# A ranking tower with nine one-hot tables: the last three tiles in an order written out piece by piece, the last first layer open in four banks

**Trace summary.** One profiled execution on the slowest core, in us unless ns is written; L12 is line 12 of the kernel. 1 busy time (PEld: TensorE's weight loads), 2 busy tenths in 40 slices (PEclk: granted clock), 3 DMA queues, 4 the chain that ended last, 5 costly groups with the idle time before them and its releaser, 6 DMA issues.

```text
span 412.9 us, 14002 instructions
## 1 busy us (share of the span) xinstructions
PE 368.3 (89%) x6241; PEld 336.2 (81%) x6241; DVE 228.1 (55%) x311; ACT 178.4 (43%) x512; POOL 271.1 (66%) x288
## 2 busy tenths in 40 slices
PE   0847867886999999999999999999999999988896
PEld 0846766785899989999899989998999989876786
DVE  3856765484736684658556774668466763221220
ACT  2316532344235453546253723454354625653332
POOL 5777777777777777777777777777777777500000
PEclk9995998798999999999999999999999999999669
DMA  7759944332333332432335233333253222100000
GB/s 192 186 138 240 265 106 117 79 85 65 81 89 80 84 80 71 110 86 71 81 90 106 71 81 84 86 82 91 67 104 88 72 53 61 46 3 2 2 2 1
DMA packets 24571, 36.08 MB, mean 87 GB/s; under 512 B 6908, under 2 KB 18300, under 8 KB 24512
## 3 DMA queue, kind: packets, MB, share of 16 engines
q1 hardware_dynamic: 15552, 16.82, 17.7%
q0 software_dynamic: 8960, 18.37, 17.2%
HBM read 35.16 MB, written 0.01 MB: 85 GB/s over the span
## 4 chain that ended last, share of the span: by engine, by line
PE 68%; POOL 19%; issue 6%; ACT 3%; DMA 2%; DVE 1%
POOL rows_in L407 19%; PE pick_ps L446 13%; PE pick_ps L448 12%; PE mlp_ps L511 10%; PE gram_ps L465 8%; PE turn_ps L429 7%; PE mlp_ps L522 7%; PE mlp_ps L507 4%; PE mlp_ps L492 3%; PE mlp_ps L480 3%; ACT pairs_row L565 2%; PE mlp_ps L533 2%; DMA rows_in<-tbl,ids_sb 1%; DMA ids_sb<-ids 1%; ACT vecs L698 1%
## 5 line engine op out<-in xcount | busy, mean ns | idle before, releaser
L407 POOL DMA_INDIRECT rows_in<-tbl,ids_sb x280 | 270.3, 965 | 86.9 <-issue 82.6
L593 DVE TENSOR_TENSOR hots<-id_rows,row_of 125x1024 fp32r<-125x1024 int32 (+1 forms) x149 | 172.6, 1173 | 110.7 <-PE pick_ps L448 106.2
L446 PE MATMUL pick_ps<-hots,tab_hi 125*128 125x256 f32 x570 | 168.6, 325 | 17.8 <-DVE hots L593 17.5
L448 PE MATMUL pick_ps<-hots,tab_lo 125*128 125x256 f32 x570 | 150.3, 292 | 0.0
L446 PEld LDWEIGHTS pick_ps<-hots,tab_hi 125*128 125x128 f32 x570 | 114.3, 201 | 20.8 <-issue 18.7
L448 PEld LDWEIGHTS pick_ps<-hots,tab_lo 125*128 125x128 f32 x570 | 114.7, 201 | 0.9
L698 ACT COPY vecs<-turn_ps 128x128 f32<-128x128 f32 (+3 forms) x154 | 64.3, 510 | 58.6 <-PE turn_ps L429 58.2
L429 PE MATMUL turn_ps<-ident,rows_in 128*128 128x128 f32 x296 | 51.8, 295 | 18.3 <-DMA rows_in<-tbl,ids_sb 13.2
L465 PEld LDWEIGHTS gram_ps<-vecs 128*26 128x26 f32 x4096 | 44.1, 104 | 12.0 <-issue 2.6
L465 PE MATMUL gram_ps<-vecs 128*26 128x26 f32 x4096 | 52.6, 192 | 1.4 <-ACT vecs L711 1.1
L429 PEld LDWEIGHTS turn_ps<-ident,rows_in 128*128 128x128 f32 x296 | 33.4, 146 | 22.1 <-DMA rows_in<-tbl,ids_sb 14.7
(11 more groups left out here) (34 smaller groups left out, 155.2 us busy)
## 6 DMA issues: line engine op xcount, KB each, us to landing
id_rows<-id_columns SPq DMA_DIRECT2D x31, 256.0 KB
rows_in<-tbl,ids_sb POOLq DMA_INDIRECT x280
vecs<-tbl SPq DMA_DIRECT2D x3, 448.0 KB
rows_in<-dense SPq DMA_DIRECT2D x16, 64.0 KB
id_rows<-id_columns SPq DMA_DIRECT2D x6, 128.0 KB
w_pairs<-W_top SPq DMA_DIRECT2D x3, 234.0 KB
w_pairs<-tbl SPq DMA_DIRECT2D x1, 560.0 KB
hidden<-tbl SPq DMA_DIRECT2D x1, 560.0 KB
```

The source lines that it names most:

```text
L407: nc.gpsimd.indirect_dma_start(rows_in[:, k % E_RING, i, :], None, tables[f], bass.IndirectOffsetOnAxis(ap=ids_sb[:, t * F + f:t * F + f + ...
L446: nc.tensor.matmul(out, tab_hi[0:KR, chunk_at[i] + c, :], hots[0:KR, a % HOT_RING, k, :], start=(c == 0), stop=False)
L448: mm = nc.tensor.matmul(out, tab_lo[0:KR, chunk_at[i] + c, :], hots[0:KR, a % HOT_RING, k, :], start=False, stop=(c == chunks[i] - 1))
L593: nc.vector.tensor_tensor(hots[0:KR, a % HOT_RING, 0:w, :], id_rows[0:KR, u % ID_RING, at:at + WIDE].unsqueeze(1).to_broadcast([KR, w, WIDE]),
```

**Old kernel.**

| | us |
|---|---|
| median of 3 executions | 414.75 |
| lowest, highest | 413.96, 466.55 |
| the profiled execution's time | 414.79 |
| its span | 412.9 |
| TensorE busy (matmuls) | 368.3 |
| VectorE busy | 228.1 |
| ScalarE busy | 178.4 |
| GpSimd busy | 271.1 |
| mean granted clock of TensorE | 0.954 |

**Computes.**

```python
B, F, D = (2048, 26, 128)
e = jnp.stack([tbl_f[ids[:, f]] for f in range(26)], axis=1)      # tables of 1,000 to 125,000 rows
sd = jnp.einsum('bfd,bd->bf', e, dense)
ss = jnp.einsum('bfd,bgd->bfg', e, e)
pairs = ss[:, iu, ju]                                             # i < j: 325 of them
h = jnp.concatenate([dense, sd, pairs, dense], axis=1)            # 607 columns
h = jnp.maximum(h @ W_top1 + b_top1, 0.0)                         # 607 x 512
h = jnp.maximum(h @ W_top2 + b_top2, 0.0)                         # 512 x 256
y = h @ W_top3                                                    # 256 x 1
```

**Change tried.** Three things change, all from tile 13 on. The order of the pieces behind the bursts of tiles 13, 14 and 15 is written out by hand in `ending()`: tile 13's three first gaps hold two picks each and its last gap nearly everything else up to tile 14's products, tile 15's four bursts have nothing between them, and tile 14's (group 7's) layers 1 and 2 stand ahead of tile 15's products. The last tile's first layer (`wide1`) runs in the four PSUM banks of picks and products, all four open at once: the dense part first, then one chunk of pairs at a time as it comes. Its `rows` are two fills of 12 and 14 features, with each fill's copies split between VectorE and ScalarE, and its three chunks of pairs go to three banks. In these tiles VectorE copies the products out before it does the pieces of that gap, not after.

```diff
@@ -160,28 +160,80 @@
     for i in range(HOT_TABLES[1], NH):
         after[0, 1 + 2 * (i - HOT_TABLES[1])] += [("table", i, 0)]
     after[2, 0] += [("w1_add", 0, 0)]
-    for g, e in enumerate(g_last[:-1]):
+    G = len(GROUPS)
+    LAST = TILES - 1
+    assert GROUPS[-3:] == [2, 1, 1]
+    for g, e in enumerate(g_last[:G - 3]):
 
         after[e + 1, 0] += rows_of(g)[:2]
         after[e + 1, 1] += rows_of(g)[2:]
         after[e + 1, 2] += pairs_of(g)[:1]
         after[e + 1, 3] += pairs_of(g)[1:]
 
+        if g == G - 4:
+            break
         layers = layer1_of(g) + layer2_of(g) + layer3_of(g)
         start, end = BURSTS * (e + 2), BURSTS * (g_last[g + 1] + 1) + 2
         for n, part in enumerate(layers):
-            t, i = divmod(start + (end - start) * n // len(layers), BURSTS)
-            if t < TILES:
-                after[t, i].append(part)
-            else:
-                late[part[0]].append(part)
-    g = len(GROUPS) - 1
-    before[TILES] = (mixed(late["layer1"], rows_of(g)) + mixed(late["layer2"], pairs_of(g))
-                     + mixed(late["layer3"], layer1_of(g)) + layer2_of(g) + layer3_of(g))
+            after[divmod(start + (end - start) * n // len(layers), BURSTS)].append(part)
+
+    LAST_FILLS = [range(0, 12), range(12, C)]
+    LAST_ON_DVE = [f for f in range(C) if f % J >= J // 2]
+
+    def last_copied(c):
+
+        features = [f for f in range(C) if first_pair[f] < (c + 1) * PC]
+        on_dve = sum(f in LAST_ON_DVE for f in features)
+        return on_dve, len(features) - on_dve
+
+    def ending():
+
+        left = [("pick", LAST - 2, s) for s in range(steps_after(LAST - 3, BURSTS - 1), STEPS)]
+        taken = [0]
+
+        def some(n):
+            taken[0] += n
+            return left[taken[0] - n:taken[0]]
+
+        def placed(first):
+            done = left[min(taken[0], len(left)) - 1][2] + 1
+            return range(first, sum(steps_to[u + 1] <= done for u in range(units_to[BLOCKS - 1], UNITS)))
+
+        a, b, c = G - 4, G - 3, G - 2
+        rows_b, pairs_b, l1_a, l2_a = rows_of(b), pairs_of(b), layer1_of(a), layer2_of(a)
+        rows_c, pairs_c, l1_b, l2_b, l2_c = rows_of(c), pairs_of(c), layer1_of(b), layer2_of(b), layer2_of(c)
+        turn = lambda t, g: [("turn", t, g)] if g < len(members[t]) else []
+        place = lambda t, which: [("place", t, which)]
+        out = {(LAST - 2, i): some(2) for i in range(BURSTS - 1)}
+        x = some(1) + l1_a[:1] + rows_b[:1] + some(2) + rows_b[1:2] + l1_a[1:2] + turn(LAST - 1, 0)
+        x += rows_b[2:3] + some(2) + rows_b[3:] + l1_a[2:3] + some(1) + turn(LAST - 1, 1) + l1_a[3:] + some(2)
+        x += pairs_b[:1] + some(1) + l2_a[:1] + pairs_b[1:2] + some(2) + turn(LAST - 1, 2)
+        early = placed(0)
+        x += place(LAST - 1, early) + l2_a[1:] + pairs_b[2:] + some(2) + turn(LAST - 1, 3) + layer3_of(a)
+        x += left[taken[0]:]
+        taken[0] = len(left)
+        x += place(LAST - 1, placed(len(early))) + turn(LAST - 1, 4)
+        out[LAST - 2, BURSTS - 1] = x
+        for i in range(BURSTS - 1):
+            out[LAST - 1, i] = l1_b[i:i + 1]
+        x = turn(LAST, 0) + place(LAST, range(UNITS - units_to[BLOCKS - 1])) + l1_b[3:] + rows_c[:1] + l2_b[:1]
+        x += rows_c[1:2] + l2_b[1:] + rows_c[2:] + turn(LAST, 1) + layer3_of(b) + pairs_c[:2] + turn(LAST, 2)
+        x += pairs_c[2:] + layer1_of(c) + turn(LAST, 3) + l2_c + turn(LAST, 4)
+        out[LAST - 1, BURSTS - 1] = x
+        g = G - 1
+        for i in range(BURSTS):
+            out[LAST, i] = []
+        tail = [("wide1", g, 0)] + layer3_of(c) + [("last_rows", g, k) for k in range(2)] + [("wide1", g, 1)]
+        for k in range(CH):
+            tail += [("last_pairs", g, k), ("wide1", g, k + 2)]
+        return out, tail + layer2_of(g) + layer3_of(g)
+
+    END, before[TILES] = ending()
...
@@ -518,7 +585,12 @@
                 n = GROUPS[g] * P
                 b = take_bank(use_at["layer2", g, m])
                 for k in range(M1):
-                    wait_taken(pe, use_at["layer1", g, k])
+                    if g < G - 1:
+                        wait_taken(pe, use_at["layer1", g, k])
+                    elif k % 2:
+                        pe.wait_ge(wide_dve, k // 2 + 1)
+                    else:
+                        pe.wait_ge(wide_act, k // 2 + 1)
                     mm = nc.tensor.matmul(mlp_ps[b][:, 0:n], w2_sb[:, k, m * P:(m + 1) * P], h1[:, k, 0:n],
...
+            def wide1(g, part):
+
+                if part == 0:
+                    pe.wait_ge(pick_taken, UNITS)
+                    pe.wait_ge(turn_taken, group_at[LAST] + 1)
+                    pe.wait_ge(gram_taken, 2 * TILES - 1)
+                if part >= 2:
+                    pe.wait_ge(last_pairs_taken, part - 1)
+                for m in [range(M1 - 1), range(M1 - 1, M1)][part] if part < 2 else range(M1):
+                    if part < 2:
+                        nc.tensor.matmul(wide_ps[m][:, 0:P], w1_dense[:, m * P:(m + 1) * P], dense_col[:, g % 3, 0, :],
+                                         start=True, stop=False)
+                    else:
+                        c = part - 2
+                        mm = nc.tensor.matmul(wide_ps[m][:, 0:P], w1_pairs[0:PC, c, m * P:(m + 1) * P],
+                                              pairs_col[0:PC, c, 0, :, :].rearrange("p j q -> p (j q)"),
+                                              start=False, stop=(c == CH - 1))
+                        if c == CH - 1:
+                            mm.then_inc(wide_full, 1)
+
+            def last_rows(g, k):
+
+                if k == 0:
+                    pe.wait_ge(gram_taken, 2 * TILES)
+                b = last_bank(k)
+                wait_taken(pe, use_at["layer3", G - 2, 0] - 1 + k)
+                for i, f in enumerate(LAST_FILLS[k][::J]):
+                    n = min(J, LAST_FILLS[k][-1] + 1 - f)
+                    mm = nc.tensor.transpose(mlp_ps[b][0:n * QUAD, i * P:(i + 1) * P],
+                                             gram[:, f * QUAD:(f + n) * QUAD], ident[:, :])
+                mm.then_inc(last_rows_full, 1)
+
+            def last_pairs(g, c):
+
+                on_dve, on_act = last_copied(c)
+                pe.wait_ge(last_rows_dve, on_dve)
+                pe.wait_ge(last_rows_act, on_act)
+                for j in range(J):
+                    mm = nc.tensor.transpose(last_pairs_ps[c][0:PC, j * QUAD:(j + 1) * QUAD],
+                                             pairs_row[0:QUAD, j, c * PC:(c + 1) * PC], ident[0:QUAD, 0:QUAD])
+                mm.then_inc(last_pairs_full, 1)
+
             share = {"pick": lambda t, s: pick(s), "turn": turn, "rows": rows, "pairs": pairs, "layer1": layer1,
-                     "layer2": layer2, "layer3": layer3}
+                     "layer2": layer2, "layer3": layer3, "wide1": wide1, "last_rows": last_rows,
+                     "last_pairs": last_pairs}
 
...
+        def take_last_rows(eng, copy, copied, k, features):
+
+            b = last_bank(k)
+            eng.wait_ge(last_rows_full, k + 1)
+            for f in features:
+                i, n = divmod(f - LAST_FILLS[k][0], J)
+                src = mlp_ps[b][n * QUAD:(n + 1) * QUAD, i * P:(i + 1) * P].rearrange("p (j v) -> p j v", j=J)
+                copy(pairs_row[0:QUAD, :, first_pair[f]:first_pair[f] + C - f], src[:, :, f:C]).then_inc(copied, 1)
 
...
@@ -651,8 +795,10 @@
             for t in range(TILES):
                 do_share(before[t])
                 for i in range(BURSTS):
+                    if t >= LAST - 2 and (i + 1) % (BURSTS // 2) == 0:
+                        take_products(t, i // (BURSTS // 2))
                     do_share(between(t, i))
-                    if (i + 1) % (BURSTS // 2) == 0:
+                    if t < LAST - 2 and (i + 1) % (BURSTS // 2) == 0:
                         take_products(t, i // (BURSTS // 2))
             do_share(before[TILES])
 
```

More of the change, by code:

```diff
@@ L182, in between @@
+    END, before[TILES] = ending()
     def between(t, i):
+        if (t, i) in END:
+            return END[t, i]
         picks = [("pick", t, s) for s in range(steps_after(t, i - 1), steps_after(t, i))]
@@ L205, in dlrm_kernel @@
     for t in range(TILES + 1):
-        for piece in before[t] + [x for i in range(BURSTS) for x in after.get((t, i), [])]:
-            if piece[0] not in ("table", "w1_add"):
+        for piece in before[t] + [x for i in range(BURSTS) for x in END.get((t, i), after.get((t, i), []))]:
+            if piece[0] in ("rows", "pairs", "layer1", "layer2", "layer3"):
                 use_at[piece] = len(use_at)
@@ L283, in dlrm_kernel @@
         bank_taken = [sem(f"bank_taken{i}") for i in range(2)]
+        wide_full = sem("wide_full")
+        wide_act = sem("wide_act")
+        wide_dve = sem("wide_dve")
+        last_rows_full = sem("last_rows_full")
+        last_rows_act = sem("last_rows_act")
+        last_rows_dve = sem("last_rows_dve")
+        last_pairs_full = sem("last_pairs_full")
```

(34 more changed lines are left out.)

**Forecast.** Gathers and a full TensorE bound it to about 360 us, then a TensorE chain with holes. The tail saves 26.1 - 10.6 - 5.4 = 10 us: 412.9 - 10 is a span near 403, time 404.5 us, range 399.5 to 410.0.

**After the run.** Run time went up by 2.2%.

| | before | after |
|---|---|---|
| median, us | 415.81 (413.96 to 466.55, 4 executions) | 424.48 (422.10 to 426.28, 4 executions) |
| ratio to before, 95% interval | | 1.022 (1.0142 to 1.0298) |
| profiled execution: time, span | 414.79, 412.9 | 424.33, 422.5 |
| TensorE busy | 368.3 | 371.5 |
| VectorE, ScalarE busy | 228.1, 178.4 | 229.1, 176.7 |

The change made the kernel slower, by about 9 us; faster by 10 us was forecast. Up to 320 us the two traces are alike (layer 3's products that start at 319.80 us before start at 319.73 after), and the last gather starts at 357.79 us after, against 357.88. So all of it happens behind 320 us.

A forecast was written before the change was run, and what follows sets the result against it.

The forecast's parts named there:

- Up to 360 us the change can do little: Before about 359 us: last gather starts at 357.88, TensorE busy 29.81 of 30 us; piece order changes, not their sum.
- New waits of 2 us against 2 won back: Ahead of tile 15's products: the order may win back 2 of 4.1 us of holes (360 to 385), against about 2 new.
- Tile 15's four bursts in a row: Tile 15's products: no stop inside the bursts was priced; new holes of about 2 us were put in front of them.
- A tail of 10.6 us: Behind tile 15's products: copies, transposes, four first-layer products, layers 2 and 3 and store take near 10.6 us, down from 26.1.
- The strongest way to the other side: Tail: halved clock doubles 5 us of matmuls, two-bank order stalls 3 us; about 410 us. Chance of within 2%: 0.31.

**Why the prediction was wrong.**

It said: the gathers and a full TensorE fix everything up to 360 us; behind that the written order moves 5.4 us of layers ahead of tile 15's products, and its new waits are no larger than those it removes; the tail behind the products falls from 26.1 to 10.6 us; 404.5 us. Measured were 424.48 us against 415.81, a ratio of 1.022 (1.0142 to 1.0298).

**The main cause is the order of the pieces of tiles 13 to 15.** With that order, and the last tile's first layer in two banks as before, the kernel took 424.42 us against 413.61 (ratio 1.0248, 1.0208 to 1.0288); with the old order and the new tail 417.21 (1.0077, 1.0035 to 1.0118). The order brings tile 15's products to their end at 403.06 us instead of 386.85. Of these 16.2 us 5.4 are the layers moved on purpose; 6.5 are idle time of TensorE beyond that of before; about 3 are tile 14's layer 1 at half clock (6.8 us from 388.2 to 395.0, where the same products at full clock are 4 x 0.89 = 3.6); about 0.9 are eight transposes of tile 14's pairs that came ahead of the products with its layers and that the prediction did not count. What is left, under 1 us, was put down to nothing. This sum is read from one trace of each kernel; that the order makes the loss is what the runs show.

The forecast itself, a span of 403 us against 422.5, missed in two places of like size: the products end 10.8 us later than 5.4 us of moved layers explain, and the tail behind them is 8.8 us longer than its sum.

- *Up to 360 us the change can do little*: false. TensorE was idle 0.34 us between 320 and 360 before, and 3.34 after. The stretch was full in the trace of before because its order put work that needs no other engine behind pieces that do. The written order set the first layer's pieces right behind the row copies that free their bank, and kept the last picks, which need no such bank, in a bunch for the end.
- *New waits of 2 us against 2 won back*: ahead of the products this step failed most. TensorE's idle time from 320 us to the end of the products went from 4.45 to 11.0 us. Part of it are copies of ScalarE that stand in its list ahead of what TensorE waits for: 2.6 us for row copies, 1.2 us for an activation behind 1.68 us of placing copies. ScalarE does one thing after the other in the order of its list: the activation starts at 377.62 us, as the last of the placing copies ends, though its products were done about 1 us earlier. That its queue is strictly first in, first out is what the Trainium skill says in "TensorE: Matmul & The Clock Gate", section "Architectural detail: the array is 16× 32×32, not 1× 128×128", and this trace agrees. With picks put into the first waits and the placing copies moved, both fell to 0.3 us each and the products ended 2.6 us earlier; the time was 422.30 us (1.0187, 1.0141 to 1.0233), no gain that shows, as the half clock behind them took part of it back.
- *Tile 15's four bursts in a row* were taken to cost their products only. TensorE stopped in them for 2.35 us, in the fourth burst, without a wait in the program. No row of the profile names the cause; that it ran out of instructions is the reading that fits. The stop stands at the same instruction in each kernel with these pieces ahead of it, 26 matmuls before the end of the burst, and 30 before it where four more matmuls had been added ahead. TensorE goes on 2.25 to 2.64 us behind the start of a transfer of instructions, in this kernel, in those with the old tail, with the moved picks and with products added in the tail, and where three layer pieces stand between the bursts again. There the transfer came 1.96 us before the stop and not 0.28, and the stop fell from 2.35 to 0.29 us. That kernel took 420.69 us, a ratio of 1.0127 (1.0059 to 1.0195); the interval overlaps that of the changed kernel, and its clock stayed up longer too. The Trainium skill, "Runtime: NRT & Kernel Launch", section "Instruction fetch mechanics", says that instructions come in blocks of 16 KiB by a queue of their own; the profile agrees, with 49 transfers of 0.80 MB together. The Trainium skill also says there that the fetch is hidden behind the time that instructions take to issue. In these products, at 2.14 us for 230 matmuls and their weight loads, it was not, by the reading above: the measurement decides.
- *A tail of 10.6 us*: it took 19.4. The sum held one round of transposes, copy and four products for the last chunk of pairs and nothing for the other two. But VectorE copies all its rows before the first chunk's copy, and TensorE's list puts the transposes of each chunk behind the products of the one before. So all three stand behind the row copies: the two further rounds took 2 x 3.37 = 6.7 us. And it went by full clock: from 404.7 to 417 us the clock was 0.50. With three useless products put into the wait for the row copies the clock came back and a round took 2.06 us; so of the 6.7 us 4.1 are the rounds and 2.6 the clock. The clock also made the first chunk's products 0.9 us longer, and layer 2 took 2.60 us instead of 1.85. The added products ended behind the copies, and the time was 422.47 us, a ratio of 1.0221 (1.0185 to 1.0257), no gain that shows. Behind the same order the old tail, in two banks, took 18.6 us: the four open banks won nothing here.
- *The strongest way to the other side* named the half clock in the tail and a stall of the two banks of 3 us, with 410 us. Both came: the half clock cost the tail about 4.2 us, and the 2.6 us of waits for row copies are waits for one of the two banks. Not in it were the stop of 2.35 us, the half clock in tile 14's layer 1 and the two further rounds.

With the pieces moved, layer pieces between the bursts and products added against the half clock, all together, the kernel took 416.60 us, a ratio of 1.0045 (1.0006 to 1.0085). That takes back about four fifths of the loss and leaves no gain. How much each part holds is known less well, since each of the three by itself gave an interval that overlaps that of the changed kernel.

**What to carry to other kernels.**

Where an engine is full in the trace, ask for each piece that waits on another engine what stands between it and the piece that it waits for; the order that was mixed evenly hid these waits here, and the one that groups pieces by kind laid them open. Moving work ahead of the last data pays only what waits and clock leave of it: here an order that moved 5.4 us of layers brought the end of the last products 16.2 us later. In a tail count every round that an engine's list puts behind the last copy, and price it at both levels of the clock.

**What the runs showed of the hardware.**

A row of 256 matmuls of 26 columns, each with its weight load, was broken behind 230 of them (2.14 us) by a stop of TensorE for which the program has no wait: 2.35 us in the changed kernel and 2.62 us in the one with the old tail, at the same place, and 0.29 us with other work between the bursts. A block of instructions was moved 2.64, 2.42 and 2.25 us before TensorE went on.

The granted clock was 1.00 from 385 to 387 us and 0.50 from 388 to 394. It went to 0.50, 1.2 GHz, at about 387.6 us (0.80 in the microsecond between), when TensorE had been busy 3.79 and 3.68 of two 5 us stretches (375 to 385 us) with no single wait over 1.3 us, and again at 404.7 us, 2 us behind the stop of 2.35 us; it came back at about 394.5 us (0.79 from 394 to 395) behind 6 us of unbroken products. In the tail it stayed low for over 12 us, through rounds broken by waits of 0.38 us for each copy. Where the stop was 0.29 us the clock was 1.00 from 403 to 409 us and 0.50 from 410. The half level is not new with the change: in the kernel before it lasted from about 385 to 398.6 us (0.74 in the stretch 384 to 386 us, 0.50 from 386 to 398, 0.84 from 398 to 400).
